# Routing of a tile spread over the next tile, root on ScalarE, expert weights in two halves

### What is the reference?

```python
t = _to_tokens(x)
t = t + _L1_attn_ref(_ln_t(t), Wq, bq, Wk, bk, Wv, bv)
t = t + _L1_ffn_ref(_ln_t(t), Wg, bg, W1, b1, W2, b2)

def _ln_t(v, eps=1e-5):
    return (v - mean(v, -1)) / sqrt(var(v, -1) + eps)

def _L1_attn_ref(x, Wq, bq, Wk, bk, Wv, bv):          # one head, top 32 of 4096
    sim = (x @ Wq + bq) @ (x @ Wk + bk).T
    topk_vals, topk_idx = top_k(sim, 32)
    return sum_k softmax(topk_vals) * (x @ Wv + bv)[topk_idx]

def _L1_ffn_ref(x, Wg, bg, W1, b1, W2, b2):           # 8 experts, top 2, hidden 1024
    top_w, top_i = top_k(x @ Wg + bg, 2)
    w = softmax(top_w) spread over the 8 experts by top_i
    return sum_e w[:, e] * (gelu(x @ W1[e] + b1[e]) @ W2[e] + b2[e])
```

### What does the change do?

In the second attention, the routing of tile n is no longer done at the end of tile n but in steps over tile n+1. The root of the layer norm, three rounds of Newton steps on VectorE, becomes a square root on ScalarE and a reciprocal; a small exponential behind it loads ScalarE's table of exponentials again. The running count of tokens per expert and the conversion of the places to integers go to GpSimd. In the experts, the two weight matrices of an expert are loaded, split and waited for by semaphores of their own; the high parts of the second weights of the next slot follow every second GELU, those of the first weights of the slot after it follow the last GELU. VectorE's piece of the weights goes from between the hidden parts to behind the split of x, and the decoding of the shares and tokens from ahead of the output's copy to behind it.

```diff
 attention_1, GpSimd:
             def scatter(n):
                 pool.wait_ge(row_ready, n + 1)
+                nc.gpsimd.tensor_copy(pos, posf).then_inc(pos_ready, 1)
+                nc.gpsimd.tensor_tensor(out=hsum, in0=hsum, in1=hits, op=ALU.add).then_inc(hsum_ready, 1)
...
 attention_1, TensorE, tile():
-                    if c == CH - 1 and scores_too:
-                        turn_norm(n)
+                    if c == 3 and prev is not None:
+                        turn_norm(prev)
                     if scores_too:
                         scores(n + 2, c)
+                    if c == 3 and prev is not None and scores_too:
+                        gate_logits(prev)
                     if c in (2, 3):
                         values(n, LAG + c)
+                    if c == (4 if scores_too else 7) and prev is not None:
+                        places(prev)
...
 attention_1, ScalarE:
+            def deviation(n):
+                act.wait_ge(var_ready, n + 1)
+                nc.scalar.activation(std, mv[:, 1:2], ACT.Sqrt, bias=eps[:, 1:2]).then_inc(std_ready, 1)
...
+                if prev is not None:
+                    deviation(prev)
+                for c in range(CH):
+                    if c == 1 and prev is not None:
+                        nc.scalar.activation(warm, eps[:, 0:1], ACT.Exp)
+                    if c == 3 and prev is not None:
                         copy_norm(prev)
...
+                    if c == 4 and prev is not None:
+                        gate_ratio(prev)
...
 attention_1, VectorE:
-                ch.link(nc.vector.tensor_scalar(var, mv[:, 1:2], LN_EPS, None, op0=ALU.add))
-                ch.link(nc.vector.tensor_scalar(rstd.bitcast(I32), var.bitcast(I32), 1, 0x7FFFFFFF,
-                                                op0=ALU.logical_shift_right, op1=ALU.bitwise_xor))
-                ch.link(nc.vector.tensor_scalar(rstd, rstd, ROOT_SCALE, None, op0=ALU.mult))
-                for _ in range(ROOT_STEPS):
-                    ch.link(nc.vector.scalar_tensor_tensor(out=root, in0=rstd, scalar=rstd, in1=var, op0=ALU.mult, op1=ALU.mult))
-                    ch.link(nc.vector.tensor_scalar(root, root, -0.5, 1.5, op0=ALU.mult, op1=ALU.add))
-                    ch.link(nc.vector.tensor_tensor(out=rstd, in0=rstd, in1=root, op=ALU.mult))
+                dve.wait_ge(std_ready, n + 1)
+                ch.link(nc.vector.reciprocal(std, std))
...
-                    take_top(n + 2, b, {CH // 2: lambda: finish_tile(n, b, r * 16 + 16)})
-                    route(n)
-                    weigh(n + 2, b)
-                    place(n)
+                if prev is not None:
+                    normalise(prev, 1 - b)
+                take_top(n + 2, b, {3: lambda: route(prev) if prev is not None else None, 4: output})
+                weigh(n + 2, b)
...
 experts, GpSimd:
-                    second_parts(r * 2 + (b + 3), 1 - b, r * 2 + (b + 1))
+                    second_parts(r * 2 + (b + 3), 1 - b, POOL_W2)
+                    add_rows(r * 2 + (b + 1), 1 - b)
+                    second_parts(r * 2 + (b + 4), b, POOL_W1)
...
 experts, TensorE:
             def up(s, b):
-                pe.wait_ge(w_split, s * (PIECES - 1) + PIECES)
+                pe.wait_ge(w_split, s * POOL_PIECES + HALF)
...
             def down(s, b):
                 pe.wait_ge(o_copied, s + 1)
+                pe.wait_ge(w_split, s * POOL_PIECES + PIECES)
...
 experts, ScalarE:
-                    for h in range(HC):
-                        gelu(r * 2 + b, b, h, r + 1)
-                        first_part(r * 2 + (b + 1), 1 - b, h, r + (b + 1))
+                for h in range(HC):
+                    gelu(s, b, h, loads)
+                    if w2_next is not None and h % 2:
+                        first_part(s + 1, 1 - b, HALF + h // 2, w2_next)
+                if w1_next is not None:
+                    for n in range(HALF):
+                        first_part(s + 2, b, n, w1_next)
...
 experts, VectorE (decode is now inside copy_o, behind the copy of the output):
-                    split_h(n, b)
+                    split_h(n)
                     split_x(n + 1)
-                    decode(n, bass.ds(n, 1), b)
-                    copy_o(n, b, r + 1)
+                    second_part(n + 2, 1 - b)
+                    copy_o(n, bass.ds(n, 1), 1 - b, r + (b + 1))
```

More of the change, by code:

```diff
@@ L21 @@
 D = C // HEADS
-ROOT_SCALE = 0.339 * 2.0 ** -64
 KC = C // P
@@ L111, in build, with load_w1, load_w2 @@
         qkv_1(nc, ctx, ps, big, wq, wk, wv, bq, bk, bv, q1_scr, tok_scr, k_parts, v_parts)
-        w_loaded = [ctx.enter_context(nc.semaphore(f"ffn_w_loaded{b}")) for b in range(2)]
+        w1_loaded, w2_loaded = ([ctx.enter_context(nc.semaphore(f"ffn_w{n}_loaded{b}")) for b in range(2)] for n in (1, 2))
         w_hi_ready, w_split, w_split_dve = (ctx.enter_context(nc.semaphore(f"ffn_{n}")) for n in ("w_hi_ready", "w_split", "w_split_dve"))
[L115 to L121, removed]
+        def load_w1(sp, e, b):
+            sp.dma_start(big[1][:, 4096 * b:4096 * b + 2048].rearrange("p (k h) -> p k h", k=KC),
+                         w1[e, :, :].rearrange("e (k p) h -> p (e k) h", p=P)).then_inc(w1_loaded[b], 16)
+        def load_w2(sp, e, b):
+            sp.dma_start(big[1][:, 4096 * b + 2048:4096 * b + 4096].rearrange("p (h c) -> p h c", h=HC),
+                         w2[e, :, :].rearrange("e (h p) c -> p (e h) c", p=P)).then_inc(w2_loaded[b], 16)
         def weight_part(part, n):
@@ L874, in _, with attention_1 @@
                     ch.step(nc.vector.tensor_tensor(out=lo, in0=v_sum, in1=hi.bitcast(F32), op=ALU.subtract))
-def attention_1(nc, ctx, ps, big, extra, cst, row, gate, q1_scr, tok_scr, q_parts, k_parts, v_parts, w_parts, wg, bg, x_slots, out,
-                e_parts, weight_part, load_weights, w_loaded, w_hi_ready, w_split):
+def attention_1(nc, ctx, ps, big, extra, cst, eps, row, gate, q1_scr, tok_scr, q_parts, k_parts, v_parts, w_parts, wg, bg, x_slots, out,
+                e_parts, weight_part, load_w1, load_w2, w1_loaded, w2_loaded, w_hi_ready, w_split):
     ident, ones = cst[:, C_ID:C_ID + P], cst[:, C_ALL:C_ALL + P]
@@ L925, in attention_1 @@
     wg_t, bg_t = take(KC * NE).rearrange("p (k e) -> p k e", k=KC), take(NE)
-    stats, mv, var, root, rstd = take(6), take(2), take(1), take(1), take(1)
+    stats, mv, std = take(6), take(2), take(1)
+    warm = take(1)
     logit, best, where = take(NE), take(NE), take(NE, U32)
@@ L974, in _, with next_q, next_tok @@
                 load_tok(slice(P * b, P * b + P), b)
-            with sp.Fori(0, PAIRS) as r:
+            def next_q(n):
+                sp.wait_ge(q_split, n + 2)
+                load_q(bass.ds(n + 2, 1))
+            def next_tok(n, b, stores):
+                sp.wait_ge(tok_stored[1 - b], stores * 16)
+                sp.sem_inc(sp_passed, 1)
+                sp.wait_ge(norm_ready, n)
+                sp.sem_inc(sp_passed, 1)
+                load_tok(bass.ds(n * P + P, P), 1 - b)
+            next_q(0)
+            store_tok(0, 0)
+            next_q(1)
+            next_tok(1, 1, 1)
+            store_tok(1, 1)
+            with sp.Fori(0, PAIRS - 1) as r:
                 for b in range(2):
-                    n = r * 2 + b
-                    sp.wait_ge(q_split, n + 2)
-                    load_q(bass.ds(n + 2, 1))
+                    n = r * 2 + (b + 2)
+                    next_q(n)
+                    next_tok(n, b, r + (b + 1))
                     store_tok(n, b)
[L982 to L986, removed]
             sp.wait_ge(s_ready, (TT + 2) * CH)
-            load_weights(sp, slice(0, 1), 0)
+            load_w1(sp, slice(0, 1), 0)
+            load_w2(sp, slice(0, 1), 0)
+            next_tok(TT - 2, 0, TT // 2 - 1)
             for b in range(2):
@@ L1020, in scatter, with row_again @@
                                             in_=row[:, :], in_offset=None).then_inc(row_free, 16)
+            def row_again(n):
+                pool.wait_ge(row_free, n * 32 + 32)
+                pool.sem_inc(row_taken, 1)
             def tile(n, more=True, last=None):
@@ L1026, in tile @@
                     second_part(n, c)
+                    if last is not None and c == CH // 2 - 1:
+                        scatter(last)
                 if last is not None:
-                    scatter(last)
-                    pool.wait_ge(row_free, last * 32 + 32)
-                    pool.sem_inc(row_taken, 1)
+                    row_again(last)
             for b in range(2):
                 split_q(b)
-            tile(0)
-            with pool.Fori(0, TT - 3) as i:
-                tile(i + 1, last=i)
             for b in range(2):
-                tile(TT - 2 + b, more=False, last=TT - 3 + b)
+                tile(b)
+            with pool.Fori(0, TT - 4) as i:
+                tile(i + 2, last=i)
+            for b in range(2):
+                tile(TT - 2 + b, more=False, last=TT - 4 + b)
             for n in range(HC):
```

(181 more changed lines are left out.)

53 lines of the change are left out of this document (25 added, 28 removed).

### What does the profiler show before the change?

One profiled execution on the slowest core, in us unless ns is written; L12 is line 12 of the kernel. 1 busy time (PEld: TensorE's weight loads), 2 busy tenths in 40 slices (PEclk: granted clock), 3 DMA queues, 4 the chain that ended last, 5 costly groups with the idle time before them and its releaser, 6 DMA issues. The chain is left out here.

```text
span 3252.0 us, 58539 instructions
## 1 busy us (share of the span) xinstructions
PE 2885.8 (89%) x18114; PEld 1738.3 (53%) x18114; DVE 2595.4 (80%) x5475; ACT 2006.7 (62%) x2800; POOL 980.9 (30%) x809
## 2 busy tenths in 40 slices
PE   6889999999999999969798889988898758888887
PEld 2412222222222222245688778878887758888887
DVE  7668888888788888857687778787877669999997
ACT  1279998999899999910555555555555435554453
POOL 2200000000000000000244444444444457877786
PEclk9999999999999999979899999999999979999999
DMA  2193101001010100032000000000000145666564
GB/s 105 65 363 140 27 1 28 20 8 27 2 27 1 27 1 1 1 100 72 14 22 20 22 20 22 20 22 20 22 20 22 46 133 170 177 187 179 170 176 111
DMA packets 137689, 212.18 MB, mean 65 GB/s; under 512 B 15744, under 2 KB 118528, under 8 KB 132096
## 3 DMA queue, kind: packets, MB, share of 16 engines
q1 hardware_dynamic: 122944, 190.32, 18.2%
q0 software_dynamic: 14528, 19.40, 3.2%
HBM read 133.49 MB, written 76.19 MB: 64 GB/s over the span
## 5 line engine op out<-in xcount | busy, mean ns | idle before, releaser
L488 ACT ACTIVATE big<-ps,big 128x1024 f32<-128x1024 f32 x1024 | 1067.5, 1126 | 114.7 <-PE ps L586 114.6
L586 PE MATMUL ps<-big 128*128 128x512 f16 x2048 | 557.9, 383 | 17.8 <-DMA big<-qk_scr 13.1
L599 PE MATMUL ps<-big 128*32 128x512 f32 x4096 | 546.1, 605 | 20.0 <-ACT big L476 20.0
L543 DVE TENSOR_TENSOR big<-big 128x1024 f32<-128x1024 f32 x320 | 392.9, 1228 | 193.5 <-ACT big L488 172.7
L586 PEld LDWEIGHTS ps<-big 128*128 128x128 f16 x2048 | 146.7, 97 | 655.9 <-ACT big L488 429.7
L1177 ACT ACTIVATE big<-ps 128x512 f32<-128x512 f32 x256 | 153.0, 598 | 476.5 <-PE ps L1057 472.1
L1011 POOL TENSOR_TENSOR w_parts<-extra,w_parts 128x512 fp32r<-128x512 f32 x256 | 333.1, 1303 | 292.8 <-ACT w_parts L1193 249.0
L545 DVE TENSOR_TENSOR big<-big 128x1024 f32<-128x1024 f32 x320 | 397.0, 1241 | 11.0
L1550 POOL TENSOR_TENSOR e_parts<-big,e_parts 128x512 fp32r<-128x512 f32 x266 | 366.7, 1565 | 127.8 <-ACT e_parts L1637 127.5
L452 POOL COPY big<-big 128x512 f32 (+1 forms) x16 | 9.8, 613 | 1204.3 <-DVE big L526 1204.3
L1643 ACT ACTIVATE ps<-ps,big 128x256 f32<-128x256 f32 x312 | 141.0, 452 | 288.0 <-PE ps L1580 287.9
(11 more groups left out here) (199 smaller groups left out, 6053.7 us busy)
## 6 DMA issues: line engine op xcount, KB each, us to landing
big<-w_in SPq DMA_DIRECT2D x78, 1024.0 KB, 7.1
x_slots<-big SPq DMA_DIRECT2D x26, 1360.0 KB, 35.5
big<-qk_scr SPq DMA_DIRECT2D x64, 256.0 KB, 6.6
big<-x_slots SPq DMA_DIRECT2D x39, 260.0 KB, 2.7
qk_scr<-big SPq DMA_DIRECT2D x64, 128.0 KB, 1.9
big<-b_in SPq DMA_DIRECT2D x39, 128.0 KB, 2.3
big<-x_in SPq DMA_DIRECT2D x8, 512.0 KB, 8.4
big<-xT_in SPq DMA_DIRECT2D x4, 1024.0 KB, 10.0
```

The costliest lines, as they stand in the source:

```text
L488: nc.scalar.activation(probs[:, g % RING_P, 2 * (u % 2):2 * (u % 2) + 2, :], ps[:, at:at + 2, :], ACT.Exp, bias=bound[hb]).then_inc(exp_do ...
L543: nc.vector.tensor_tensor(out=tmp[g % 2], in0=a, in1=b, op=ALU.add).then_inc(sum_done, 1)
L586: last = nc.tensor.matmul(ps[:, at + a, :], kst[hb][:, P * k:P * k + P], qst[hb][:, 2048 * half + 512 * (u // (2 * GROUPS)):][:, 0:512], s ...
L599: last = nc.tensor.matmul(ps[32 * j:32 * j + 32, PS_O, :], vh[hb][:, 4 * r + j, :], probs[:, g % RING_P, j, :], start=(r == 0), stop=(r == ...
```

### What were the times without the change?

| | before |
|---|---|
| time, median of 3 runs | 3255.58 us (3254.59 to 3257.79) |
| the profiled execution: its time, its span | 3253.84 us, 3252.0 us |
| TensorE / VectorE / ScalarE / GpSimd busy, whole span | 89% / 80% / 62% / 30% |
| second attention, 1800 to 2560 us: the same four busy, in us | 678.0 / 608.0 / 407.4 / 317.2 of 760 |
| experts, 2700 to 3200 us: the same four busy, in us | 430.1 / 468.5 / 257.0 / 396.8 of 500 |
| granted TensorE clock in these two stretches | 0.96 and 0.94 |

### What was predicted before the run?

The prediction took the experts to be bound by GpSimd's own work, about 14 us a slot. From 3255.6 us it took 75 (second attention) and 55 (experts), giving 3125 us, 8 in 10 between 3075 and 3185.

### What happened to the run time?

Slower: a run takes 1.6% more time than it did.

The changed kernel took 3306.11 us (median of 4 runs, 3304.35 to 3308.42) where the kernel before took 3255.09 us (4 runs, 3253.08 to 3257.79). The ratio is 1.0157, with a 95% interval from 1.0139 to 1.0174: slower by 51 us. The two stages went opposite ways.

What follows compares the result with a forecast made beforehand.

Steps and rivals of the forecast that it cites:

- The first term: Second attention: root on ScalarE and row turned one tile later take off some 70 of 78.6 us waits, 75 in all.
- The second term: Experts: GpSimd runs a slot ahead, so a slot falls from 15.4 to about 14 us; 38 slots, some 55 us.
- The step that failed: Experts: GpSimd, able to run a slot ahead, bounds the slot by its own work, about 14 us.
- That sum: Experts, GpSimd's work a slot: seven parts of 1.57 us and two issues of 1.62 us, 14.2 us, somewhat less through overlap.
- The strongest way to end slower: Table loads reach the scores' path (80 us) and VectorE's weight part adds 1 us a slot: about 3295 us; slower 0.06.
- The other half of that scenario: Second attention: both ScalarE table loads come onto the scores' path, 2.57 us times 31 tiles, 80 us, eating the first gain.

### Why was the prediction wrong?

The forecast was 3125 us with a range from 3075 to 3185; measured were 3306 us. It had two terms.

The first term, some 75 us off by taking the serial root and the routing out of TensorE's way, was right in its mechanism and too small: with the change's attention alone the kernel went from 3252.3 to 3147.6 us, 104.6 us off. The forecast took away the wait for the normalised row (74.0 us in 28 tiles, and it did go), and all waits together went from 94.5 to 31.8 us. What is left is a wait of at most 1.2 us a tile for VectorE's test of the picked scores. The forecast left out the granted clock, which rose from 0.96 to 1.00 of full speed as the pauses shrank; TensorE's own work in the same 28 tiles fell by 37 us. ScalarE's two table loads a tile (1.28 us each) were there as forecast; no wait of TensorE in these tiles ended on ScalarE.

The second term, some 55 us off in the experts, had the wrong sign: a slot of 15.4 us became one of 19.6 us, 157 us more in all. The step that failed was that GpSimd, able to run a slot ahead, would bound the slot by its own time alone, 14.2 us, as though VectorE could work beside it. (That sum was high as well: it adds mean times of spans that overlap in the trace, where GpSimd was busy for 396.8 us of the 500, 12.2 us a slot.) The row of the kernel before said otherwise: a step of VectorE on two elements stood 4.19 us, and the forecast itself noted that it seemed to wait until GpSimd pauses. That row was read as a cost which the change removes, and not as a rule for the new order: in the kernel before that wait lay ahead of the output's copy, while TensorE still had products to do (to 2900.15 us in the slot below), and at the turn of the slot GpSimd ran out of parts and paused. The timeline of the kernel before at such a turn, VectorE and then GpSimd:

```profile
2897.84 3.48 DVE L1681 SCALAR_TENSOR_TENSOR big<-big,owner 128x2 f32<-128x2 f32 x1
...
2901.98 0.69 DVE L1697 TENSOR_TENSOR big<-ps,big 128x512 f32<-128x512 f32 x1
2902.70 0.61 DVE L1701 TENSOR_SCALAR big<-big 128x256 f32<-128x256 f32 x2
2903.24 0.41 DVE L1668 CAST h_parts<-ps 128x256 fp32r<-128x256 f32 x1
...
2896.96 4.34 POOL L1550 TENSOR_TENSOR e_parts<-big,e_parts 128x512 fp32r<-128x512 f32 x3
2903.60 5.58 POOL L1550 TENSOR_TENSOR e_parts<-big,e_parts 128x512 fp32r<-128x512 f32 x4 [2.31 <-ACT e_parts L1637]
```

The decoding's step (L1681) ends with GpSimd's run, at 2901.3 us, and in GpSimd's pause of 2.31 us the copy, the scaling and the first hidden part go through. The change fills this pause.

The main cause of the measured outcome is that GpSimd, a slot ahead, runs five second parts without a pause (6.8 us) across the end of each slot. One of VectorE's steps that work on SBUF alone stands until that run is over, the hidden parts of the next slot come late, and TensorE waits 5.9 us a slot for them where it had waited 2.1 us for GpSimd. One wait shows it: with GpSimd held back until VectorE has scaled the output, and nothing else altered, the changed kernel took 3065.7 us in place of 3306.1 us, 13.4 us a slot in place of 19.6 us. GpSimd was then busy for 398.0 of 440 us, so the bound by GpSimd's own work, which the forecast had expected of the change, came with the wait.

No single step is the cause. With the weights' piece moved alone the kernel took 3287.2 us and the decoding stood (5.19 us); with piece and decoding both moved it took 3250.3 us and the scaling stood (2 x 2.79 us). Nor is it the load of the first weights, whose issue the change had put behind the decoding: loaded one slot sooner it no longer held ScalarE up, and the kernel took 3287.1 us. Nor is it the new order of the parts, which the kernel with GpSimd held back shares.

The clock made it worse: in the experts it was granted at 0.94 before, at 0.84 in the changed kernel, where TensorE paused 5.9 us a slot, and at 1.00 with GpSimd held back. A mean of 0.84 lies between the two levels of 1.2 and 2.4 GHz, so part of the stage ran at the lower one: behind a pause of 6.33 us products begin 0.21 us apart, and later in the same slot 0.12 us apart. No run parts pause and clock, but the rows give an estimate. TensorE's busy time a slot was 13.3 us before (430.1/32.4) and 14.1 us in the changed kernel (353.0/25.0), so of the 4.6 us that a slot of this stretch grew by (15.4 to 20.0), some 0.8 us are slower products and 3.8 us the longer pause (2.1 to 5.9).

The strongest way to end slower that the forecast named was near: VectorE's weight part, moved to where GpSimd works without pause, stands as long as the decoding did. It happened (7.1 to 8.0 us in 15 of 25 slots; in the other 10 the decoding stood 5.2 to 5.7 us), but was priced at 1 us a slot, and slower had a chance of 0.06. The other half of that scenario, table loads on the path of the scores, did not come.

What VectorE's operands have to do with it: with the piece of the weights made to read PSUM, in the middle of GpSimd's run a copy with one operand from PSUM took its usual 0.69 us, and the step just behind it, with all operands in SBUF, 5.23 us. The Trainium skill, "SBUF — State Buffer", section "Who interferes with whom", states that a VectorE instruction with two SBUF inputs contends with a GpSimd instruction that reads SBUF, that one in a two-port mode contends with GpSimd, and that one with at most one SBUF input outside these modes does not. The trace agrees, with those two numbers. Whether the scaling, which has one operand and stood 2.79 us, was in such a mode no run shows. The same section says, of the two-port modes, that whichever issues first holds the shared ports for its whole instruction and the other blocks; here VectorE stood through five instructions of GpSimd (6.8 us), not through one (1.3 us), so a run without pauses acted as one.

### What carries over to other kernels?

Where VectorE and GpSimd share a stage as here, look for the longest run of GpSimd on SBUF without a pause, and for the VectorE steps on SBUF alone that meet it; each can cost the whole rest of the run, however small it is (5.2 us for two elements). Place the runs under VectorE steps that read PSUM, with a wait on GpSimd if need be: letting an engine run ahead can take away the pause that another lived on. When a tiny step shows a long time in the profile, ask what it waits for and where the new order will put the same wait.

### What did the runs show of the hardware?

A step of VectorE on SBUF alone did not get in between GpSimd's instructions of one run: in each of the 25 slots of the changed kernel from 2700 to 3200 us one stood 5.2 to 8.0 us and ended within 0.6 us of the run's end. In the kernel before the decoding's first step stood 3.5 to 4.9 us in all 32 slots, to the end of a run of three parts. It made no difference whether a step had 2 or 512 elements a partition, two operands or, as the scaling with piece and decoding moved, one. Beside GpSimd's issues of the indirect DMA such steps took their own time where they were over before the run began: the decoding 0.21 us, the piece 0.69 us. A piece that began up to 0.7 us ahead of the run by the trace stood to its end all the same. GpSimd itself was no slower in a long run: seven parts in 8.78 us, 1.25 us each.

The granted clock followed TensorE's pauses both ways: 0.96 to 1.00 in the attention, where waits of 94.5 us in 28 tiles became 31.8 us, and 0.94, 0.84 and 1.00 in the experts with pauses of 2.1, 5.9 and 0.8 us a slot (27.5 us in 33 slots with GpSimd held back). Thus pauses taken away gave back more than their own length: 100 us in the 28 tiles for 62.7 us of waits.
